# Attention results of two head groups brought to token rows at once, in a two-layer transformer block

**Profiler page.** The page is one execution under the profiler, slowest core; times in us unless marked ns, Lnnn a source line. Parts: engine busy times, 40 slices in busy tenths (PEclk is TensorE's granted clock), DMA queues, the critical chain, the costliest instruction groups (busy, mean ns, idle before and its releaser), DMA issues.

```text
span 195.4 us, 4306 instructions; the slowest of 8 cores (194.8 to 195.4 us)
## 1 busy us (share of the span) xinstructions
PE 181.8 (93%) x1524; PEld 145.3 (74%) x1524; DVE 162.2 (83%) x341; ACT 103.5 (53%) x198; POOL 99.7 (51%) x142
## 2 busy tenths in 40 slices
...
GB/s 146 265 19 158 165 67 207 197 76 140 78 1 0 77 1 3 243 79 0 5 2 0 54 3 184 139 4 1 81 133 116 6 1 95 70 5 0 54 0 54
DMA packets 11860, 14.30 MB, mean 73 GB/s; under 512 B 1280, under 2 KB 10688, under 8 KB 11840
## 3 DMA queue, kind: packets, MB, share of 16 engines
...
q0 software_dynamic: 1056, 2.36, 4.6%
...
...
## 4 chain that ended last, share of the span: by engine, by line
PE 64%; DVE 27%; issue 5%; ACT 1%; POOL 1%; DVEq 0%; ACTq 0%
PE ps L757 7%; DVE negm L1270 6%; PE ps L946 6%; PE ps L793 6%; PE ps L991 5%; PE ps L975 4%; PE ps L899 4%; PE ps L874 4%; PE ps L808 3%; PE ps L826 3%; PE ps L834 3%; DVE work L558 3%; PE ps L870 3%; PE ps L829 3%; DVE q_neg L547 2%
## 5 line engine op out<-in xcount | busy, mean ns | idle before, releaser
L1270 DVE TENSOR_REDUCE negm<-ps 128x4 f32<-128x768 f32 (+4 forms) x40 | 38.9, 1001 | 1.7 <-PE ps L839 0.9
L1082 ACT ACTIVATE work<-ps 128x1024 f32<-128x1024 f32 (+3 forms) x40 | 32.0, 827 | 10.4 <-PE ps L874 7.3
L681 POOL TENSOR_TENSOR ln_rs<-ln_ve,neg_half 128x1 f32<-128x1 f32 x16 | 10.3, 644 | 46.7 <-DVE ln_ve L1176 46.6
L757 PE MATMUL ps<-identb 128*128 128x512 bf16 x94 | 26.1, 407 | 2.2 <-POOLq L636 2.2
L568 POOL TENSOR_TENSOR work<-work,q_scale 128x768 f32<-128x768 f32 (+4 forms) x18 | 17.7, 986 | 18.1 <-DVE work L559 17.5
L1014 ACT ACTIVATE work<-ps 128x256 f32<-128x256 f32 (+3 forms) x38 | 16.3, 435 | 9.9 <-PE ps L899 6.3
L554 POOL TENSOR_TENSOR work<-work,q_inv 128x768 f32<-128x768 f32 (+4 forms) x18 | 17.5, 970 | 0.0
L757 PEld LDWEIGHTS ps<-identb 128*128 128x128 bf16 x94 | 9.1, 103 | 11.2 <-issue 2.2
L899 PE MATMUL ps<-work 128*32 128x256 f32 (+3 forms) x352 | 17.4, 321 | 0.0
L826 PE MATMUL ps<-rows 127*128 127x128 f32 (+3 forms) x64 | 15.7, 355 | 1.0 <-DVE negm L1270 0.7
L865 PE MATMUL ps<-rows 128*128 128x256 f32 (+1 forms) x96 | 15.9, 296 | 0.1
...
## 6 DMA issues: line engine op xcount, KB each, us to landing
...
```

Source lines behind the costliest of these rows:

```text
L757: pe.matmul(ps[:, bank, :], identb[:, :], repeated(identb, 4), start=True, stop=True, skip_group_check=True)
L1082: act.activation(dst, head_columns(s, n, heads)[:, :, skip:n], ACT.Exp, scale=HD ** -0.5)\
L1270: dve.tensor_reduce(dst, src, AX_X, ALU.max, negate=True).then_inc(sems["max_done"], 1)
```

**Old kernel.**

| what | before |
|---|---|
| time, median of 3 (lowest, highest) | 197.18 us (197.16, 197.2) |
| time of the profiled execution | 197.48 us |
| its span on the slowest core | 195.4 us |
| TensorE busy | 181.8 us (93%), 26.1 us of it in 94 warm matmuls |
| VectorE busy | 162.2 us (83%) |
| ScalarE busy | 103.5 us (53%) |
| GpSimd busy | 99.7 us (51%) |
| VectorE busy from 36 to 52 us, from 68 to 89 us | 15.82 of 16 us, 19.82 of 21 us |
| TensorE busy from 135 to 157 us, from 157 to 173 us | 21.84 of 22 us, 15.97 of 16 us |
| chain that ended last | TensorE 64%, VectorE 27%, issue 5% |

**Reference program.**

```python
def reference(x, gamma, beta, w_qkv, L0 ffn weights, L1 weights and biases):
    x = x + causal_attention(layernorm(x), gamma, beta, w_qkv)      # 16 heads of 16
    x = x + fp4_ffn(layernorm(x), w_gate, w_up, w_down)             # 704 hidden
    x = x + window_attention(layernorm(x), Wq, bq, Wk, bk, Wv, bv, Wo, bo)   # window 64
    x = x + int_ffn(layernorm(x), w_gate, w_up, w_down)             # 768 hidden
    return x
# attention: softmax(q k^T * d**-0.5 + mask) v ; fp4: blocks of 16, scaled and rounded to the FP4 grid
# int_ffn: integer weights times 1/127 ; gate by silu
```

**Patch.**

`out` now takes two head groups: the ScalarE copy of a group goes into one half of a doubled `oT_raw`, TensorE makes four transposes into one full bank where it made two into half of one, and one reciprocal and one multiplication by VectorE (in layer 0 also one addition by GpSimd) serve both groups. The low part of the first half of the first weights (`w0.0`) is made by GpSimd, the other (`w0.1`) still by VectorE. The ones around the values (`vpad`) are written by ScalarE, as its first step, with a copy of a constant, where VectorE had a memset. For the `u` steps ScalarE also waits for the last steps of the feed-forward step before. All five order lists are written anew; warm matmuls go from 94 to 89.

```diff
+NO = NG // 2
 "DVE":
-kpad.0.0 kpad.0.1 ln.0.0.0 ln.0.1.0 ln.0.0.1 ln.0.1.1 tp.0.0 w0.0 tp.0.1 w0.1 tp.0.1 tp.0.0 wq.0.0 ln.1.1.0 ln.1.0.0
-qk.0.0 qk.0.1 vpad.0 ln.1.0.1 wq.0.3 ln.1.1.1 max.0.0.0 max.0.0.1 wq.1.0 max.0.1.0 max.0.1.1 qk.1.0 max.0.2.0
+kpad.0.0 kpad.0.1 ln.0.0.0 ln.0.1.0 ln.0.0.1 ln.0.1.1 tp.0.0 tp.0.1 w0.1 tp.0.1 tp.0.0 wq.0.0 ln.1.1.0 qk.0.0
+ln.1.0.0 qk.0.1 ln.1.0.1 ln.1.1.1 wq.0.3 max.0.0.0 max.0.0.1 wq.1.0 max.0.1.0 max.0.1.1 max.0.2.0 max.0.2.1 wq.1.3
...
 "Pool":
-qpad.0.0 ln.0.0.0 ln.0.1.0 wq.0.1 ln.1.0.0 qpad.0.1 ln.1.1.0 masks.0 masks.1 wq.0.4 tp.1.0 tp.1.1 wq.1.1 wt.0.0
+qpad.0.0 qpad.0.1 ln.0.0.0 ln.0.1.0 w0.0 wq.0.1 ln.1.1.0 ln.1.0.0 masks.0 wq.0.4 tp.1.0 masks.1 tp.1.1 wq.1.1 wt.0.0
...
 def unit_before(step):
-    return ("u", step[1], step[2] - 2) if step[0] == "u" else c_before(step, 2)
+    if step[0] == "u":
+        return ("u", step[1], step[2] - 2) if step[2] >= 2 else ("u", step[1] - 1, step[2] + 2)
+    return c_before(step, 2)
...
-        rsum = sb("rsum", [P, T, GH])
+        rsum = sb("rsum", [P, T, 2 * GH])
...
 # GpSimd
+                if kind == "w0":
+                    pool.wait_ge(*at("w0_hi", step))
+                    pool.tensor_tensor(w_qkv0[1][:, i, :], w0_stage[:, i, :], w_qkv0[0][:, i, :].bitcast(F32), ALU.subtract)\
+                        .then_inc(sems["w0_lo0"], 1)
...
 # TensorE
                 elif kind == "out":
-                    pe.wait_ge(*at("oT_ready", ("pv", i, step[2], key_tiles(i)[-1])))
-                    for t in range(T):
-                        last = pe.transpose(ps[:, s, t * P:(t + 1) * P], oT_raw[:, t * P:(t + 1) * P], ident[:, :])
+                    pe.wait_ge(*at("oT_ready", ("pv", i, 2 * step[2] + 1, key_tiles(i)[-1])))
+                    for u in range(2):
+                        for t in range(T):
+                            last = pe.transpose(ps[:, s, (2 * t + u) * P:(2 * t + u + 1) * P], oT_raw[:, u, t * P:(t + 1) * P],
+                                                ident[:, :])
...
 # ScalarE
+                if kind == "vpad":
+                    copy(v_pad[:, :, :, :], unit[:, 0:1].unsqueeze(1).unsqueeze(1).to_broadcast([P, 2 * T, NH, 2 * HD]))\
+                        .then_inc(sems["v_padded"], 1)
...
                 elif kind == "pv":
                     act.wait_ge(*at("pv_done", step))
-                    if pv_last:
-                        act.wait_ge(*at("oT_tok", ("out", *pv_last[1:3])))
-                    pv_last = step
-                    copy(oT_raw, ps[:, s, 0:HS]).then_inc(sems["oT_ready"], 1)
+                    g = step[2]
+                    act.wait_ge(*at("oT_tok", ("out", i, g // 2 - 1) if g >= 2 else ("out", i - 1, NO - 1)))
+                    copy(oT_raw[:, g % 2, :], ps[:, s, 0:HS]).then_inc(sems["oT_ready"], 1)
...
 # VectorE
-                elif kind == "vpad":
-                    dve.memset(v_pad[:, :, :, :], 1.0).then_inc(sems["v_padded"], 1)
...
-                    o4 = ps[:, s, 0:HS].rearrange("p (t j n) -> p t j n", t=T, j=GH)
+                    o4 = ps[:, s, :].rearrange("p (t j n) -> p t j n", t=T, j=2 * GH)
                     ch.link(dve.reciprocal(rsum[:, :, :], o4[:, :, :, HD]))
-                    tt(o_tok[:, :, g * GH * HD:(g + 1) * GH * HD].rearrange("p t (j n) -> p t j n", n=HD),
-                       o4[:, :, :, 0:HD], rsum[:, :, :].unsqueeze(3).to_broadcast([P, T, GH, HD]),
+                    tt(o_tok[:, :, g * 2 * GH * HD:(g + 1) * 2 * GH * HD].rearrange("p t (j n) -> p t j n", n=HD),
+                       o4[:, :, :, 0:HD], rsum[:, :, :].unsqueeze(3).to_broadcast([P, T, 2 * GH, HD]),
                        ALU.mult).then_inc(sems["o_ready"], 1)
```

More of the change, by code:

```diff
@@ L132 @@
     "PE": """
[L133 to L157, removed]
+warm.11@0 tp.0.0@3 warm.1@0 tp.0.1@7 warm.11@0 qk.0.0@2 qk.0.1@0 v.0@1 warm.4@4 tp.1.1@0 tp.1.0@4 warm.3@5
@@ new lines @@
+max.0.0.0@5 max.0.0.1@6 warm.3@3 wt.0.0@1 wt.0.1@4 negmax.0.0@2 max.0.1.0@7 max.0.1.1@5 qk.1.0@0 negmax.0.1@3
+max.0.2.0@6 max.0.2.1@4 warm.2@7 exp.0.0.0@1 qk.1.1@7 negmax.0.2@4 max.0.3.0@1 max.0.3.1@5 exp.0.0.1@3 warm.1@2
+exp.0.1.0@0 pv.0.0.0@2 pv.0.0.1 exp.0.1.1@5 negmax.0.3@3 max.1.0.0@6 max.1.0.1@0 wt.1.0@2 max.1.0.2@4 wt.1.1@3
+max.1.0.3@0 exp.0.2.0@6 exp.0.2.1@5 pv.0.1.0@2 pv.0.1.1 negmax.1.0@3 max.1.1.0@0 max.1.1.1@6 max.1.1.2@4 out.0.0@2
+max.1.1.3@0 exp.0.3.0@6 wt.2.0@2 wt.2.1@3 pv.0.2.0@4 exp.0.3.1@5 negmax.1.1@0 max.1.2.0@6 pv.0.2.1 max.1.2.1@2
@@ new lines @@
+max.1.2.2@0 max.1.2.3@6 pv.0.3.0@3 pv.0.3.1 exp.1.0.0@4 out.0.1@0 exp.1.0.1@2 exp.1.0.2@4 v.1@0 wt.3.0@4 wt.3.1@3
+negmax.1.2@6 exp.1.0.3@5 max.1.3.0@0 warm.2@2 max.1.3.1@6 exp.1.1.0@2 max.1.3.2@4 pv.1.0.0@0 pv.1.0.1 pv.1.0.2
+pv.1.0.3 exp.1.1.1@1 exp.1.1.2@3 exp.1.1.3@5 exp.1.2.0@1 max.1.3.3@6 pv.1.1.0@0 pv.1.1.1 pv.1.1.2 pv.1.1.3 tpF.1.0@5
+negmax.1.3@2 exp.1.2.1@3 exp.1.2.2@6 out.1.0@2 u.1.0@0 u.1.1@3 pv.1.2.0@7 exp.1.2.3@1 exp.1.3.0@5 wt.4.0@2
+exp.1.3.1@3 pv.1.2.1 pv.1.2.2 pv.1.2.3 exp.1.3.2@0 exp.1.3.3@3 pv.1.3.0@7 pv.1.3.1 pv.1.3.2 pv.1.3.3 warm.2@5
@@ new lines @@
+out.1.1@1 tpF.1.1@5 warm.3@6 wt.4.1@1 u.1.2@5 u.1.3@0 warm.2@4 wt.5.0@6 wt.5.1@5 warm.5@4 hT.1.0@3 warm.7@4 dn.1.0@3
+hT.1.1@0 warm.7@4 tpF.2.0@0 dn.1.1 u.2.0@0 warm.3@4 hT.1.2@2 u.2.1@6 dn.1.2@0 hT.1.3@4 warm.3@5 tp.2.0@5 tpF.2.1@1
+dn.1.3 u.2.2@6 u.2.3@0 tp.2.1@5 warm.1@3 hT.2.0@3 warm.1@2 qk.2.0@4 qk.2.1@0 dn.2.0@6 hT.2.1@7 v.2@4 warm.1@2 dn.2.1
+max.2.0.0@0 max.2.0.1@2 hT.2.2@5 warm.4@7 negmax.2.0@3 max.2.1.0@0 max.2.1.1@6 warm.1@4 dn.2.2@0 negmax.2.1@2
+max.2.2.0@4 max.2.2.1@6 hT.2.3@1 exp.2.0.0@2 exp.2.0.1@4 dn.2.3 negmax.2.2@6 exp.2.1.0@4 exp.2.1.1@6 tp.3.0@1
@@ new lines @@
+pv.2.0.0@4 pv.2.0.1 tp.3.1@0 max.2.3.0@6 max.2.3.1@1 qk.3.0@0 negmax.2.3@3 exp.2.2.0@6 pv.2.1.0@1 pv.2.1.1
+exp.2.2.1@4 qk.3.1@7 out.2.0@0 exp.2.3.0@1 exp.2.3.1@4 pv.2.2.0@0 pv.2.2.1 max.3.0.0@2 max.3.0.1@0 pv.2.3.0@6
+pv.2.3.1 warm.2@7 negmax.3.0@3 max.3.1.0@4 max.3.1.1@0 v.3@3 out.2.1@6 negmax.3.1@7 max.3.2.0@0 exp.3.0.0@3
+tpO.2.0@7 tpO.2.1@2 max.3.2.1@0 exp.3.0.1@3 exp.3.1.0@5 wo.2.0@7 wo.2.1@1 negmax.3.2@2 max.3.3.0@4 max.3.3.1@2
+exp.3.1.1@0 pv.3.0.1@6 pv.3.0.2 pv.3.0.3 negmax.3.3@3 exp.3.2.0@4 pv.3.1.1@2 pv.3.1.2 pv.3.1.3 exp.3.2.1@0 tpF.3.1@7
@@ L158 @@
+out.3.0@6 exp.3.3.0@2 tpF.3.0@4 exp.3.3.1@0 pv.3.2.1@5 pv.3.2.2 pv.3.2.3 c.3.0@3 c.3.1@2 pv.3.3.1@4 pv.3.3.2
+pv.3.3.3 c.3.2@7 out.3.1@4 c.3.3@0 tpO.3.0@2 tpO.3.1@6 c.3.4@3 warm.1@1 wo.3.0@7 wo.3.1@4 c.3.5@5 dc.3.0@4 dc.3.1
+dc.3.2 dc.3.3 warm.2@1 tpF.4.0@5 tpF.4.1@1 dc.3.4 dc.3.5 c.4.0@2 c.4.1@6 c.4.2@4 warm.3@0 c.4.3@5 c.4.4@6 dc.4.0@7
+c.4.5@0 dc.4.1 dc.4.2 dc.4.3 warm.2@3 dc.4.4 warm.1@3 dc.4.5
 """,
     "ACT": """
-w0.0 w0.1 tp.0.0 tp.0.1 qk.0.0 qk.0.1 wq.0.2 qpad.1.0 kpad.1.0 v.0 tp.1.0 tp.1.1 negmax.0.0 wt.0.0 wt.0.1 qk.1.0
@@ L161 @@
[L161 to L170, removed]
@@ L171 @@
-c.3.0 c.3.1 h1.3.0 pv.3.3.3 h1.3.1 c.3.2 tpO.3.0 tpO.3.1 c.3.3 h1.3.2 h1.3.3 c.3.4 c.3.5 h1.3.4 h1.3.5 tpF.4.1
-tpF.4.0 c.4.0 c.4.1 h1.4.0 c.4.2 h1.4.1 h1.4.2 c.4.3 c.4.4 h1.4.3 c.4.5 h1.4.4 h1.4.5
+vpad.0 w0.0 w0.1 tp.0.0 tp.0.1 qk.0.0 qk.0.1 wq.0.2 v.0 qpad.1.0 tp.1.0 tp.1.1 kpad.1.0 wt.0.0 wt.0.1 negmax.0.0
+qpad.1.1 wq.1.2 negmax.0.1 wload.2 exp.0.0.0 qk.1.0 qk.1.1 kpad.1.1 exp.0.0.1 exp.0.1.0 exp.0.1.1 pv.0.0.1
+negmax.0.2 negmax.0.3 bload.0 wt.1.0 wt.1.1 wq.2.2 exp.0.2.0 exp.0.2.1 wload.3 pv.0.1.1 bsplit.0 bload.1 negmax.1.0
@@ new lines @@
+exp.0.3.0 wt.2.0 wt.2.1 negmax.1.1 exp.0.3.1 bsplit.1 pv.0.2.1 wload.4 wq.3.2 pv.0.3.1 exp.1.0.0 exp.1.0.1 exp.1.0.2
+v.1 wt.3.0 wt.3.1 negmax.1.2 exp.1.0.3 wq.4.2 exp.1.1.0 exp.1.1.1 wload.5 pv.1.0.3 exp.1.1.2 exp.1.1.3 exp.1.2.0
+pv.1.1.3 tpF.1.0 negmax.1.3 exp.1.2.1 exp.1.2.2 u.1.0 u.1.1 biases.0 exp.1.2.3 exp.1.3.0 wq.5.2 exp.1.3.1 pv.1.2.3
+exp.1.3.2 exp.1.3.3 wt.4.0 pv.1.3.3 tpF.1.1 wt.4.1 u.1.2 u.1.3 wt.5.0 wt.5.1 hT.1.0 hT.1.1 tpF.2.0 u.2.0 hT.1.2
+u.2.1 hT.1.3 tp.2.0 tpF.2.1 u.2.2 u.2.3 tp.2.1 hT.2.0 qk.2.0 qk.2.1 hT.2.1 hT.2.2 negmax.2.0 negmax.2.1 hT.2.3
@@ new lines @@
+exp.2.0.0 exp.2.0.1 negmax.2.2 exp.2.1.0 exp.2.1.1 tp.3.0 pv.2.0.1 tp.3.1 negmax.2.3 qk.3.0 exp.2.2.0 exp.2.2.1
+pv.2.1.1 qk.3.1 exp.2.3.0 exp.2.3.1 pv.2.2.1 pv.2.3.1 negmax.3.0 negmax.3.1 exp.3.0.0 tpO.2.0 tpO.2.1 exp.3.0.1
+exp.3.1.0 negmax.3.2 exp.3.1.1 pv.3.0.3 negmax.3.3 pv.3.1.3 exp.3.2.0 tpF.3.1 exp.3.2.1 tpF.3.0 exp.3.3.0 exp.3.3.1
+pv.3.2.3 c.3.0 c.3.1 pv.3.3.3 h1.3.0 h1.3.1 c.3.2 c.3.3 tpO.3.0 tpO.3.1 h1.3.2 c.3.4 h1.3.3 h1.3.4 c.3.5 h1.3.5
+tpF.4.0 tpF.4.1 c.4.0 c.4.1 h1.4.0 c.4.2 h1.4.1 h1.4.2 c.4.3 c.4.4 h1.4.3 c.4.5 h1.4.4 h1.4.5
@@ new lines @@
+ln.1.0.0 qk.0.1 ln.1.0.1 ln.1.1.1 wq.0.3 max.0.0.0 max.0.0.1 wq.1.0 max.0.1.0 max.0.1.1 max.0.2.0 max.0.2.1 wq.1.3
+qk.1.0 qk.1.1 max.0.3.0 max.0.3.1 wq.2.0 max.1.0.0 max.1.0.1 max.1.0.2 max.1.0.3 wq.2.3 max.1.1.0 max.1.1.1 out.0.0
+max.1.1.2 max.1.1.3 wq.3.0 max.1.2.0 max.1.2.1 max.1.2.2 wq.3.3 out.0.1 max.1.2.3 lnF.1.0.0 wq.4.0 lnF.1.1.0
+lnF.1.0.1 max.1.3.0 xq.1.0.0 max.1.3.1 max.1.3.2 wq.4.3 xq.1.0.2 max.1.3.3 lnF.1.1.1 xq.1.1.0 tpF.1.0 wq.5.0
```

(6 more changed lines are left out.)

60 lines of the change are left out of this document (31 added, 29 removed).

**Estimate beforehand.** The chain was taken as VectorE's, nearly full, up to about 89 us and TensorE's from about 135 us. The terms -0.9 - 1.2 + 0.3 = -1.8 us gave 195.4 us, 8 times in 10 between 193.0 and 197.7 us.

**Outcome.** New time over old: 1.0261, so slower.

The kernel after the change takes 202.55 us (median of 4, 202.33 to 203.58) against 197.19 us (197.16 to 197.48): ratio 1.0261, 95% interval 1.0247 to 1.0275. It is 2.6% slower, where 0.9% faster was forecast. The profiled execution took 202.36 us.

What follows compares the result with a forecast made beforehand.

Steps and rivals of the forecast that it cites:

- First step: At the head: GpSimd makes the low part of the first weights in its idle gap; first products start 0.9 us sooner.
- Second step: Before 89 us, after the head: VectorE loses 3.6 us through memset and `out` pairs; a third counts, 1.2 us gained.
- Third step: In layer 1: the `out` pairs give nothing, and the last pair comes out about 0.3 us later.
- The way named to the other side: Layer 0: norms wait for both head groups, VectorE waits about 1.5 us each side; 199.3 us, chance of slower 0.23.

**Why the prediction was wrong.**

**What slowed the kernel.** The new GpSimd order starts instructions just ahead of VectorE's layer-norm scaling at two places of the path, the low part of the first weights at the head (7.4 us) and the issue of a DMA and a bias addition near 135 us. They hold it for their whole length: 1.9 us instead of 0.41 at the head on six of eight cores, and 2.32 us on all eight near 135 us (1.24 before). TensorE idles behind it, and on some cores its granted clock then falls from 2.4 GHz (1.00) towards 1.2 GHz (0.5). With two waits that start those GpSimd steps after the scaling, and six warm matmuls at a third gap, 1.0261 fell to 1.0048, with everything else of the change left in: some 4.2 of 5.15 us. With warm matmuls in the gaps, and both holds left in, it was 1.0177: the clock is about 1.65 us of it, and the holds themselves about 2.55 us (1.0177 - 1.0048). These shares are differences between kernels and taken to add up; the warm matmuls in the gaps are in them.

**First step: the low part of the first weights fits into GpSimd's idle 5.80 us "beside VectorE's other half", so the first products start 0.9 us sooner.** This is the step that failed. The size was good (1.80 us, 2 estimated) and GpSimd was idle. But the gap was looked at on GpSimd's row alone. VectorE has an instruction in it, the scaling at 7.42 us, on which TensorE's transposes and all behind them hang. GpSimd started 0.03 to 0.07 us ahead of it on six cores, and the first products came 0.7 us later (12.27 to 12.28 us on three cores, before 11.61 to 11.68) or, where the clock fell as well, 1.8 us later (13.37 to 13.46 on the other three). They came sooner only on the two cores whose weights arrived so late that VectorE began first, by 0.5 us. With a wait that makes GpSimd start after the scaling they came 0.2 us sooner on all cores (11.37 to 11.43). So even without the hold the term was too large.

**Second step: 3.6 us more are taken from VectorE before 89 us, and a third, 1.2 us, counts.** The 3.6 us is itself a sum too large: the memset and the pairs make 1.76 + 1.4 = 3.2 us, and 3.6 comes out only with the 0.37 us that VectorE stood idle ahead of the memset. The memset (1.76 us) did leave VectorE, and a pair of `out` steps costs it 0.250 + 0.424 = 0.67 us (0.63 forecast) instead of 0.99. But the 16 scalings of the layer norms, six of them held by GpSimd, took 6.1 us more (14.2 us, before 8.1), so that VectorE was busy for 162.6 us where it was for 162.2. Nothing of the 1.2 us shows: on the two cores that were not held at the head, and were 0.5 us ahead there, layer 1 begins no sooner than before (113.47 and 113.66 us, before 113.42 to 113.65). That the held scalings between 59 and 90 us are the reason is not shown: with all six freed the kernel took 199.28 us, no measurable change from 199.6 us with the one near 135 us freed alone.

**Third step: in layer 1 the pairs give nothing, and the last comes out 0.3 us later.** The sign was right and the size short. The kernel before with the pairing alone took 198.78 us, ratio 1.0069 (1.0046 to 1.0092), with no fall of the clock. Its cores end 0.7 to 1.4 us later, on six of them all of it arising after about 138 us, where TensorE is full. Which step there costs it stays open, and so does whether it counts in the new orders: one core of the whole change, with the second hold removed and the first absent, kept its clock and ended at 194.9 us, as before.

**The way named to the other side: the layer norms of layer 0 begin later because both head groups must be done, 1.5 us on each side, 199.3 us.** The direction was the measured one, the mechanism was not. With the pairing alone layer 1 begins level with before on most cores (113.56 to 113.67 us on six of eight, before 113.42 to 113.65), and in the new orders it does so on the two cores that were not held at the head, so next to nothing was lost up to there; most of the loss of the whole change is made by which of two engines starts first.

**What the sum lacked: the clock.** It took full clock for granted, as all eight cores had it before (0.997 to 1.000). After the change two cores of the profiled execution lost it at both places and ended at 200.4 and 200.6 us, five lost it once (198.3 to 199.5 us), and one never (196.8 us). Between that one and the slowest lie 3.8 us; 2.36 of them stand at the first products already (13.46 against 11.10 us), and 2.31 still at the start of layer 1 (115.97 against 113.66). Since the slowest of eight cores is the time, a fall that only some cores show was paid in all four executions of the changed kernel: in each at least one core had a mean clock of 0.983 or less. The Trainium skill ("TensorE: Matmul & The Clock Gate", "Part 1: The HAM clock gate") states that TensorE has two clocks, 1.2 and 2.4 GHz, and is set to the lower one when it has been idle; the trace agrees, with eleven warm matmuls in 4.22 us behind the idle stretch on the slowest core and in 2.54 us on the one that did not wait; on three other cores, with the same hold and 1.40 to 1.52 us of idle time in place of 1.68, no fall followed, nor did one on two cores that idled 2.03 and 2.04 us near 135 us.
